# Last batch of a hybrid block: attention issued ahead of the other batch's FFN, last norm and output by token halves

**Trace summary.** How to read it: one execution, slowest core, us unless ns; L and a number is a source line. 1 busy time by engine, 2 the same in 40 slices (tenths; PEclk the granted TensorE clock), 3 DMA queues, 4 the chain that set the end, 5 groups by cost and what they waited for, 6 DMA issues and landing times.

```text
span 459.3 us, 8915 instructions
## 1 busy us (share of the span) xinstructions
PE 392.8 (86%) x3254; PEld 304.6 (66%) x3254; DVE 329.6 (72%) x649; ACT 187.5 (41%) x311; POOL 200.6 (44%) x261
## 2 busy tenths in 40 slices
PE   2476777788998999999999999899999799977774
PEld 1365565556876788668876887588758577755563
DVE  7897577755988588877887798769884956495243
ACT  3861231063328332743166324823382318316322
POOL 5248135145407741575238442845263415324313
PEclk9999789799999999999999999999999999999989
DMA  6800190049005510381009100930064005400000
GB/s 203 277 0 1 47 117 24 2 61 102 1 0 72 71 47 0 49 93 46 0 18 121 46 0 2 114 48 0 4 86 76 2 1 70 73 23 4 1 23 24
DMA packets 23075, 22.39 MB, mean 49 GB/s; under 512 B 2947, under 2 KB 22531, under 8 KB 23043
## 3 DMA queue, kind: packets, MB, share of 16 engines
q1 hardware_dynamic: 23046, 21.99, 29.1%
HBM read 7.08 MB, written 2.10 MB: 20 GB/s over the span
## 4 chain that ended last, share of the span: by engine, by line
PE 46%; DVE 27%; issue 9%; POOL 8%; ACT 6%; DMA 1%; SPq 0%; POOLq 0%; DVEq 0%; ACTq 0%
PE ffn_ps L1144 13%; PE ffn_side L1158 7%; DVE h L739 4%; DVE stats L728 3%; PE att_ps L1168 3%; DVE nmax L832 3%; PE att_ps L1175 3%; PE att_side L1273 3%; PE att_side L1115 3%; ACT pexp L560 3%; POOL rstd L378 2%; PE ffn_side L1107 2%; DVE up L777 2%; PE att_side L1242 2%; DVE nmax L835 2%
## 5 line engine op out<-in xcount | busy, mean ns | idle before, releaser
L394 POOL TENSOR_TENSOR hid_lo<-hid,hid_hi 128x512 f16<-128x512 f32 x64 | 74.5, 1169 | 68.7 <-ACT hid_hi L533 68.4
L777 DVE SCALAR_TENSOR_TENSOR up<-th,ffn_ps 128x512 f32<-128x512 f32 x64 | 43.7, 683 | 42.2 <-ACT th L528 25.1
L528 ACT ACTIVATE th<-ffn_ps,k_tanh 128x512 f32<-128x512 f32 x64 | 44.3, 693 | 70.5 <-PE ffn_ps L1144 70.4
L421 POOL TENSOR_SCALAR_AFFINE_SELECT pexp<-pexp 128x512 f32<-128x512 f32 x64 | 53.4, 861 | 30.3 <-ACT pexp L560 30.3
L1158 PE MATMUL ffn_side<-wd_q,hid_hi 128*128 128x256 f16 x256 | 60.0, 280 | 7.1 <-POOL hid_lo L394 6.9
L375 POOL TENSOR_SCALAR vs<-mv 128x2 f32<-128x2 f32 x32 | 6.5, 202 | 131.6 <-DVE mv L733 131.2
L1158 PE MATMUL ffn_side<-wd_q,hid_lo 128*128 128x256 f16 x256 | 59.8, 279 | 0.0
L533 ACT CAST hid_hi<-hid 128x512 f16<-128x512 f32 x64 | 40.0, 624 | 37.3 <-DVE hid L782 31.5
L560 ACT ACTIVATE pexp<-att_ps 128x1024 f32<-128x1024 f32 x64 | 48.9, 827 | 5.0 <-PE att_ps L1224 4.8
L782 DVE SCALAR_TENSOR_TENSOR hid<-up,ffn_ps 128x512 f32<-128x512 f32 x64 | 43.7, 683 | 6.1 <-PE ffn_ps L1144 3.3
L832 DVE TENSOR_REDUCE nmax<-att_ps 128x4 f32<-128x1024 f32 x32 | 38.8, 1214 | 2.3 <-PE att_ps L1192 2.1
(11 more groups left out here) (172 smaller groups left out, 870.0 us busy)
## 6 DMA issues: line engine op xcount, KB each, us to landing
w_f<-parts SPq DMA_DIRECT2D x48, 128.0 KB, 4.7
q_even<-parts SPq DMA_DIRECT2D x24, 128.0 KB, 4.3
k_even<-parts SPq DMA_DIRECT2D x24, 128.0 KB, 5.4
xin<-in_x SPq DMA_DIRECT2D x8, 256.0 KB, 2.7
out<-x SPq DMA_DIRECT2D x8, 256.0 KB, 2.2
w_f<-in_w_up SPq DMA_DIRECT2D x1, 1024.0 KB, 8.8
w_f<-in_w_gate SPq DMA_DIRECT2D x1, 1024.0 KB, 10.9
w_f<-in_w_down SPq DMA_DIRECT2D x1, 1024.0 KB, 13.4
```

Source lines behind the costliest of these rows:

```text
L394: g.tensor_tensor(hid_lo[:, 2 * u:2 * u + 2], hid[:, u % 2], hid_hi[:, 2 * u:2 * u + 2], ALU.subtract).then_inc(s_hlo[f], 1)
L421: g.affine_select(out=blocks, in_=blocks, compare_op=ALU.is_ge, fill=0.0, base=0, pattern=[[0, HG], [1, P]], channel_multiplier=-1).then_i ...
L528: a.activation(th[:, u % 2], ffn_ps[2 * u % 3][:, :], ACT.Tanh, scale=k_tanh[:, 0:1]).then_inc(s_th[f], 1)
L777: v.scalar_tensor_tensor(up1[:, u % 2], th[:, u % 2], 1.0, ffn_ps[k % 3][:, :], ALU.add, ALU.mult).then_inc(s_up1[f], 1)
```

**Old kernel.**

| what | value |
|---|---|
| timed, median of 3 | 458.29 us |
| profiled execution, its own time / its span | 461.0 / 459.3 us |
| busy over the span: PE, DVE, ACT, POOL | 86%, 72%, 41%, 44% |
| 400 to 409 us: PE, DVE busy (of 9.0) | 6.34, 7.28 us |
| 420 to 430 us: PE, DVE, ACT, POOL busy (of 10) | 8.08, 1.39, 7.93, 7.09 us |
| 430 to 440 us: the same | 6.84, 3.92, 1.16, 0.89 us |
| granted TensorE clock 430-440, 440-450, 450-460 us | 1.00, 0.83, 0.92 |
| tanh L528, `high` L533, mean | 693, 624 ns |
| `hidden_low` L394, mean | 1169 ns |
| row maxima of one group, L832 and L835, at 404.08 us | 1.19 + 0.68 us |
| scores of one group, at 403.08 us, from first to last start and end | 1.3 us |
| output store, median from issue to landing | 2.2 us |

**Task.**

```python
x = L0_attn_a_x                                   # (8, 256, 256)
x = x + recurrence(_layernorm(x))                 # 32 complex states, C, D
x = x + _L0_ffn_ref(_layernorm(x), W_up, W_gate, W_down)
x = x + _L0_attn_b_ref(_layernorm(x), Wq, bq, Wk, bk, Wv, bv, Wo, bo)
x = x + _L0_ffn_ref(_layernorm(x), W_up, W_gate, W_down)
# _L0_ffn_ref: silu(x wu) * (x wg), hidden 1024 wide, then wd; wu, wg, wd ternary
# _L0_attn_b_ref: softmax(q k / 4, causal) v per head, then Wo and bo
```

**Modification.** The scores and row maxima of group 0 of batch 7 move into the end of the trip in front, ahead of `project_out` and `residual3` of batch 6. In the last trip TensorE takes `up_gate` (0, 1, 2), the turned maxima, `up_gate` (3, 4), and then spreads steps 5, 6 and 7 between the attention's groups. ScalarE's list is reordered; VectorE takes all row maxima before any of `hidden`. GpSimd's `last_trip` is not edited. The output projection, residual and norm statistics of batch 7 go by token halves, in separate PSUM banks; the last transposes use `att_side` and no longer wait for the residual of batch 6. The last `down` takes quarters 0 to 2 of both halves and then quarter 3 of both, whose fp16 rest VectorE now makes; the last residual and store go by halves.

```diff
--- before.py
+++ after.py
@@ -152,6 +152,9 @@
         att_side = ctx.enter_context(nc.psum_tensor("att_side", [P, 512], F32))
         ffn_side = ctx.enter_context(nc.psum_tensor("ffn_side", [P, 512], F32))
         side = [att_side, ffn_side, ffn_side, ffn_side]
+
+        last_wo = (att_side[:, 0:D], att_ps[:, 1, 0:D])
+        last_down = (ffn_side[:, 0:D], att_ps[:, 0, 0:D])
 
 
         s_nu = sem("nu_theta_in")
@@ -231,6 +234,11 @@
         s_wo = sem("wo_done")
         s_x3 = sem("x3_ready")
         s_out = sem("out_written")
+        s_wo_half = sem("last_wo_halves_done")
+        s_last = sem("last_norm_steps")
+        s_last_lo = sem("last_hidden_low_ready")
+        s_dn_half = sem("last_down_halves_done")
+        s_res_half = sem("last_residual_halves_ready")
 
         N2 = 2 * NG
         ST = 16 * (len(Q_PART) + len(K_PART))
@@ -346,8 +354,10 @@
             trip(B - 3, 1, load=False)
             trip(B - 2, 0, load=False)
             last_trip(B - 1, 1)
-            store(B - 1)
-            sp.wait_ge(s_out, B * 16)
+            for t in range(TT):
+                sp.wait_ge(s_res_half, t + 1)
+                sp.dma_start(o_v[B - 1][:, t], x4[:, t]).then_inc(s_out, 16)
+            sp.wait_ge(s_out, (B + 1) * 16)
 
 
         @block.gpsimd
@@ -508,7 +518,7 @@
             trip(B - 2, load=False, rec=False)
             last_trip(B - 1)
             norm_rstd(3, B - 1)
-            for u in range(NE // 2):
+            for u in range(NE // 2 - 1):
                 hidden_low(1, B - 1, u)
 
 
@@ -516,10 +526,11 @@
         def _(act):
             a = nc.scalar
 
-            def copy_hT(n, q):
+            def copy_hT(n, q, src=None):
                 act.wait_ge(s_tr[n], q + 1)
                 dst = hT[n] if n in hT else hT_hi[n]
-                a.copy(dst[:, :, :], side[n][:, :].rearrange("p (k t) -> p k t", k=KD)).then_inc(s_hi[n], 1)
+                src = side[n] if src is None else src
+                a.copy(dst[:, :, :], src[:, :].rearrange("p (k t) -> p k t", k=KD)).then_inc(s_hi[n], 1)
 
             def tanh(f, q, u):
                 act.wait_ge(s_ug[f], q * NE + 2 * u + 1)
@@ -686,20 +697,20 @@
             def last_trip(b):
                 copy_hT(3, b - 1)
                 tanh(1, b - 1, 0)
+                max_turned(b)
                 tanh(1, b - 1, 1)
-                max_turned(b)
                 high(1, b - 1, 0)
+                exp(b, 0)
+                tanh(1, b - 1, 2)
+                exp(b, 1)
                 high(1, b - 1, 1)
-                tanh(1, b - 1, 2)
-                tanh(1, b - 1, 3)
-                exp(b, 0)
-                high(1, b - 1, 2)
-                exp(b, 1)
                 exp(b, 2)
                 copy_heads(b, 0)
+                tanh(1, b - 1, 3)
                 exp(b, 3)
+                high(1, b - 1, 2)
+                copy_heads(b, 1)
                 high(1, b - 1, 3)
-                copy_heads(b, 1)
                 copy_oT(b)
 
             first_trip()
@@ -708,7 +719,7 @@
                 trip(b)
             trip(B - 2, rec=False)
             last_trip(B - 1)
-            copy_hT(3, B - 1)
+            copy_hT(3, B - 1, att_side)
             swiglu(1, B - 1, range(NE // 2))
             high(1, B - 1, NE // 2 - 1)
 
@@ -740,10 +751,11 @@
                                           ALU.subtract, ALU.mult)
                 ins.then_inc(s_h[m], 1)
 
-            def low(m, q):
+            def low(m, q, src=None):
 
                 dve.wait_ge(s_hi[m], q + 1)
-                v.tensor_tensor(hT_lo[m][:, :, :], side[m][:, :].rearrange("p (k t) -> p k t", k=KD),
+                src = side[m] if src is None else src
+                v.tensor_tensor(hT_lo[m][:, :, :], src[:, :].rearrange("p (k t) -> p k t", k=KD),
                                 hT_hi[m][:, :, :], ALU.subtract).then_inc(s_lo[m], 1)
 
             def recurrence(q):
@@ -1060,6 +1072,8 @@
                     hidden(0, b + 2, (2,))
                 ffn_residual(1, b - 1, x3, x4)
                 dve.wait_ge(s_res[1], b)
+                if not rec:
+                    row_max(b + 1, 0)
                 residual3(b, x3)
                 if rec:
                     hidden(0, b + 2, (3,))
@@ -1067,19 +1081,27 @@
             def last_trip(b):
 
                 moments(3, b - 1, x3)
-                row_max(b, 0)
+                row_max(b, 1)
                 normalise(3, b - 1, x3)
-                row_max(b, 1)
+                row_max(b, 2)
                 low(3, b - 1)
-                row_max(b, 2)
-                hidden(1, b - 1, (0,))
                 row_max(b, 3)
                 max_parts(b)
-                hidden(1, b - 1, range(1, NE))
+                hidden(1, b - 1, range(NE))
                 normalise_heads(b, 0)
                 normalise_heads(b, 1)
-                residual3(b, x1)
-                moments(3, b, x1)
+
+                dve.wait_ge(s_xbo, b + 1)
+                for t in range(TT):
+                    dve.wait_ge(s_wo_half, t + 1)
+                    v.tensor_tensor(x1[:, t], last_wo[t], x2b[:, t], ALU.add).then_inc(s_last, 1)
+                    dve.wait_ge(s_last, 2 * t + 1)
+                    v.bn_stats(stats[:, 3, t], x1[:, t]).then_inc(s_last, 1)
+                dve.wait_ge(s_last, 2 * TT)
+                settled(dve)
+                for t in range(TT):
+                    ins = v.bn_aggr(mv[:, 3, t], stats[:, 3, t])
+                ins.then_inc(s_mv[3], 1)
                 normalise(3, b, x1)
                 ffn_residual(1, b - 1, x3, x4)
 
@@ -1090,21 +1112,27 @@
             trip(B - 3, load=False)
             trip(B - 2, load=False, rec=False)
             last_trip(B - 1)
-            low(3, B - 1)
+            low(3, B - 1, att_side)
             hidden(1, B - 1, range(NE))
+            dve.wait_ge(s_hhi[1], B * (NE // 2))
+            v.tensor_tensor(hid_lo[:, NE - 2:NE], hid[:, 1], hid_hi[:, NE - 2:NE], ALU.subtract).then_inc(s_last_lo, 1)
             dve.wait_ge(s_out, (B - 1) * 16)
-            ffn_residual(1, B - 1, x1, x4)
+            for t, src in enumerate(last_down):
+                dve.wait_ge(s_dn_half, t + 1)
+                v.scalar_tensor_tensor(x4[:, t], src, k_down[:, 1:2], x1[:, t], ALU.mult,
+                                       ALU.add).then_inc(s_res_half, 1)
 
 
         @block.tensor
         def _(pe):
             t_ = nc.tensor
 
-            def transpose_norm(m, q):
+            def transpose_norm(m, q, out=None):
                 pe.wait_ge(s_h[m], q + 1)
+                out = side[m] if out is None else out
                 for t in range(TT):
                     for c in range(KD):
-                        ins = t_.transpose(side[m][:, c * T + t * P:c * T + (t + 1) * P],
+                        ins = t_.transpose(out[:, c * T + t * P:c * T + (t + 1) * P],
                                            h[m][:, t, c * P:(c + 1) * P], ident[:, :])
                 ins.then_inc(s_tr[m], 1)
 
@@ -1408,31 +1436,42 @@
                 if rec:
                     up_gate(0, b + 2, (2,))
                 down(1, b - 1, 1)
+                if not rec:
+                    pe.wait_ge(s_oT, b + 1)
+                    scores(b + 1, 0, 1 - odd)
                 project_out(b)
                 if rec:
                     up_gate(0, b + 2, (3,))
 
             def last_trip(b, odd):
+                scores(b, 1, odd)
+                scores(b, 2, odd)
+                transpose_norm(3, b - 1)
+                scores(b, 3, odd)
+                up_gate(1, b - 1, (0, 1, 2))
                 pe.wait_ge(s_x3, b)
-                scores(b, 0, odd)
-                scores(b, 1, odd)
-                transpose_norm(3, b - 1)
-                scores(b, 2, odd)
-                up_gate(1, b - 1, (0, 1))
-                scores(b, 3, odd)
-                up_gate(1, b - 1, (2, 3))
                 turn_max(b)
-                up_gate(1, b - 1, (4, 5, 6, 7))
+                up_gate(1, b - 1, (3, 4))
                 logits_t(b, 0, odd)
                 logits_t(b, 1, odd)
-                for g in range(NG):
-                    weigh_v(b, g)
-                    if g + 2 < NG:
-                        logits_t(b, g + 2, odd)
+                up_gate(1, b - 1, (5,))
+                weigh_v(b, 0)
+                logits_t(b, 2, odd)
+                weigh_v(b, 1)
+                up_gate(1, b - 1, (6,))
+                logits_t(b, 3, odd)
+                weigh_v(b, 2)
+                up_gate(1, b - 1, (7,))
+                weigh_v(b, 3)
                 turn_heads(b, 0)
                 turn_heads(b, 1)
                 turn_back(b)
-                project_out(b)
+                pe.wait_ge(s_oT, b + 1)
+                for t in range(TT):
+                    for c in range(KD):
+                        ins = t_.matmul(last_wo[t], oT[:, c, t * P:(t + 1) * P], wo_s[:, c],
+                                        start=(c == 0), stop=(c == KD - 1))
```

(20 more changed lines are left out.)

**Estimate beforehand.** From 402 us on, batch 7's chain of attention, norm, FFN and store was taken to bound the kernel. Projection +5.4, behind it -0.9, tail -1.4 summed to +3.1 us: 461.4 us, range 458.4 to 464.4.

**Outcome.** Slower: a run takes 1.6% more time than it did.

The changed kernel takes 466.77 us (median of 5 runs, 464.71 to 466.97) against 458.29 us: a ratio of 1.0164, 95% interval 1.0138 to 1.019, so slower, by less than 2%. A second comparison gave 466.56 against 459.45 us, 1.0135 (1.006 to 1.021). The forecast was 461.4 us, range 458.4 to 464.4: the right side, but +3.1 us where +8.5 by the medians and 7.5 by the first ratio were measured, and the time lies above the range.

What follows compares the result with a forecast made beforehand.

Steps and rivals of the forecast that it cites:

- masks behind low parts: GpSimd, last trip: mask 0 starts at about 422.2 against 421.39 us, mask 3 ends at about 433.1 instead of 428.2.
- how much later the projection of the last batch comes: Output projection of batch 7, after the last masks and `weigh_v`: some 5.4 us later.
- a lower clock: TensorE after its longer waits: a lower granted clock could add one or two us, outside the +3.1 us sum.
- the forecast gain of 0.9 us from halves and the dropped wait: Behind batch 7's projection: halves save about 0.6 us; transposes no longer wait for batch 6's 0.67 us residual.
- The tail: Last `down` and store: matmuls cover the wait for GpSimd's last low part, last half's store starts earlier; about 1.4 us.
- The sum: Whole kernel: +5.4 - 0.9 - 1.4 = +3.1 us, giving 461.4 us; chance of slower 0.68.
- The early lead: Front of the last trip: first `exp` starts near 416.6 instead of 420.23 us, a gain then lost on GpSimd.

Runs made afterwards that it cites:

- second profile: The changed kernel, unedited, timed and profiled once more: 466.56 us (464.07 to 468.22), its profiled execution 466.8 us.

**Why the prediction had the side right and the size wrong.**

Three terms are used here. A mask is GpSimd's causal masking of what ScalarE's `exp` made for one of the four attention groups (0 to 3) of the last batch. A low part is the fp16 rest that GpSimd makes of one of the four quarters (0 to 3) of the other batch's hidden tile, once ScalarE has made the fp16 copy. The halves are the end of the change: projection, residual, statistics, last `down` and store of the last batch by token halves.

**The main cause: masks behind low parts of the other batch's FFN.** The kernel became slower, 466.8 us against 458.3, because the change made ScalarE produce the fp16 copies of hidden quarters 1 and 2 only behind the `exp` of groups 1 and 3, while GpSimd's untouched list still made the low parts of those quarters ahead of masks 0 and 2. The masks began 3.7 and 4.6 us after their `exp` had ended, and TensorE waited 3.0 and 3.8 us for them. With the low parts moved behind the masks, and nothing else, the kernel took 456.7 us instead of 466.8. This was forecast, and holds: mask 3 was to end at 433.1 us and ended at 433.9. It turns on each engine working through its list in order, which the trace shows: GpSimd idled 5.5 us at a low part, and in the last 2.6 of them a finished `exp` lay ready for its mask. The Trainium skill, page "PSUM — Partial Sum Buffer", section "Engine vs sequencer instructions", says that the queues of ScalarE, VectorE and GpSimdE "are strict FIFO"; the trace agrees.

**The term that was mis-sized: how much later the projection of the last batch comes.** The prediction said 5.4 us. Measured it is 9.0 us in the first profile of the changed kernel (1.1 for the scores put ahead of the other batch's projection, and 37.15 - 29.27 = 7.9 from the other batch's residual to the copy of the attention's result) and 9.5 in the second (1.1 + 8.4). Two things were missing. The first is the 1.1 us: the prediction booked the scores moved into the trip in front as a gain alone and put what they cost there at nothing, but TensorE now takes them ahead of the other batch's projection. The second is the clock: the chain was summed with TensorE at its upper clock. In fact, after the waits of 3.0 and 3.8 us the granted clock was 0.83 of full over 420 to 440 us, a mix of its two levels, 1.2 and 2.4 GHz, and eight `weigh_v` matmuls took 1.08 us where they take 0.64. With the waits left in place and 56 matmuls put into them whose result nobody reads, the clock stayed at 1.00 and the same stage took 34.30 us: 1.1 + 5.0 = 6.1 us late, within 0.7 of the forecast. The lower clock is the other 2.9 to 3.4 us. The Trainium skill, page "TensorE: Matmul & The Clock Gate", section "Part 1: The HAM clock gate", names the same two levels and says that activity releases the throttle; the run with the filled waits agrees. The prediction did name a lower clock, as one or two us that could come on top, and left it out of the likeliest case: that was the error of judgement, since the sum itself made TensorE wait for the masks.

The two waits are not the only source of the lower clock. With the low parts behind the masks TensorE did not wait for mask 0, and the clock still was 0.73 over 420 to 425 us. There TensorE had been busy for 2.59 of the 5.00 us from 415 to 420 us, against 4.21 before the change: three of the four `up_gate` steps that had stood in that stretch stand elsewhere. How much of the 2.9 to 3.4 us goes back to that was not measured by itself.

**The clock reached further in the usual case.** In the second profile of the changed kernel, whose mean clock (0.952) and time (466.8 us) are those of four of the first five executions, the lower clock also covered the projection and the start of the other batch's `down`: 1.7 us more from the attention's copy to the last transposed copy. There the forecast gain of 0.9 us from halves and the dropped wait came out as 1.2 us at the full clock and as a loss of 0.5 us (8.28 against 7.81) at the lower one.

**The tail was right, and gained more by the clock.** Forecast: 1.4 us from the last `down` without a gap and the split store. Measured from the last hidden product to the end: 459.3 - 450.81 = 8.5 us before, 463.0 - 455.83 = 7.2 after, so 1.3. A further 1.7 us, which the prediction did not have, came ahead of that: the stretch from the last transposed copy to the last hidden product shrank from 11.39 to 9.72 us. In both profiles of the kernel before, the last `up_gate` began at the upper clock and fell to the lower (a matmul every 0.21 us instead of 0.11); in all six profiles with the halves it ran at the upper clock. With the halves alone the kernel took 456.0 us, 0.7% below the kernel before, where 2.3 us had been expected of them and the ratio gives 3.2. Why the clock stays up was not isolated: TensorE runs from the projection through `down` into the transposes without the 1.0 us wait that it had, which fits.

**The sum.** By the second profile, the usual case: +1.1 (scores ahead) + 8.4 (to the attention's copy) + 0.5 - 2.9 (behind the last transposed copy) = +7.1 us, against the forecast +3.1. By the first profile, which was the fastest of its five executions, it is 1.1 + 7.9 - 1.2 - 3.0 = +4.8 us. The two comparisons gave ratios of 1.0164 and 1.0135, which are 7.5 and 6.2 us. The first medians differ by more, 8.5 us, since 458.29 us was a low draw: the means of the same runs differ by 7.6, and later medians of the kernel before were 459.4 to 459.7.

**The early lead was real and worth nothing.** The first `exp` does start about 3.3 us earlier, as forecast (3.6). With the masks in their right place the last `exp` starts only 0.3 us earlier, counted from the other batch's residual, and 1.1 us had been paid to get group 0's scores in front. That kernel took 456.7 us, the halves alone 456.0, with overlapping intervals of their ratios (0.9911 to 0.9966, and 0.9908 to 0.9952): the reordered attention brings nothing measurable even when GpSimd's list fits. The clock had a part in this as well. In every profile with the reordered attention TensorE fell to the lower clock between 405 and 410 us (0.66 in the changed kernel, 1.00 before), behind a wait of 1.93 us for row maxima that is 0.97 us in the kernel before. What that costs was not measured by itself.

**What to carry to other kernels.**

When one engine's list is reordered, walk every other engine's list against it: an instruction that waits for something now made later holds up all that stands behind it, here a mask that was on the critical chain behind a low part that was not. Price work that is moved forward at the place where it lands: here the moved scores cost 1.1 us there. Price each wait that a change gives TensorE twice, once as the wait and once as the lower clock that the matmuls behind it may run at. Split a compound change before judging it: here its half-wise end alone gained 0.7%, and the rest took back about three times that.

**What the runs showed of the hardware.**

Matmuls whose result is thrown away made the stage faster in which TensorE had waited. 56 of them in waits of 3.0 and 3.8 us raised the granted clock from 0.83 to 1.00 over 20 us and cut that stage from 37.15 and 37.73 us to 34.30. The median went from 466.8 to 463.0 us, with four executions from 462.2 to 466.1.

A program on one core does not have one time. Nine of ten executions of the kernel before on one chip spread from 456.8 to 461.0 us with mean clocks of 0.961 to 0.985, the tenth took 463.9 us at 0.951, and two profiles of one kernel differed in which stretch ran at the lower clock. Two profiles were compared here by stages, and a stage repeated within 0.03 us where both had the same clock in it (19.88 and 19.85, 7.81 and 7.82).
